# Four written-out instruction orders replaced by one order spread by estimated cost

## The diff under test

The four written orders go, and `braid` gets another meaning. One order `ORDER_F` is put together by small functions. Its `+` numbers are shares, not counts: each unit has an estimated cost, the sum of all costs of the plan is dealt out in proportion to the `+` numbers, and as many units are put at a `+` as its share pays for. The same `ORDER_F` is spread over the plan of passes 1 and 7, over that of passes 2 to 6 and over that of pass 8. Two amendments follow: pass 1 gets `C0` to `C13` behind every fourth D, and in passes 2 to 6 the token `Rb0` is put behind the last D of the first expert (`D 7`).

```
-ORDER_1 = (
...
-ORDER_STEADY = (
-    "+1 f0 +3 r2x r2 +2 f1 +2 f1x +9 f2 f2x A0 +1 Rx0 +2 Ra0 +5 Rb0 +2 Rc0 +4 Zx0 +5 A1 +1 Z0 +1 Rx1 +1 Ra1 +1 Rb1 +7 "
-    "Rc1 +1 Zx1 Z1 +3 f5 f5d +1 g5 +4 f6 +2 f6x +2 Q0 +1 Q1 Qx0 +1 Qx1 +5 Q2 Q3 Qx2 Qx3 X +2 K0 +8 T0 Tx0 K1 +3 T1 +1 "
-    "Tx1 +2 m0 +1 m1 +1 m2 +4 j0 N0 Nx0 +1 Sa0 E0 +2 Sb0 +2 Wa0 Wb0 Sa1 +1 E1 +3 Sb1 +1 Wa1 +1 V0 +1 Wb1 +1 Sa2 E2 +2 "
-    "Sb2 Wa2 +2 V1 Wb2 Sa3 E3 +1 Sb3 Wa3 V2 +1 Wb3 +2 K2 +1 V3 O0 T2 Tx2 +1 K3 +3 T3 +3 Tx3 +2 m3 +1 m4 +1 m5 +1 j1 "
-    "+2 N1 Nx1 +2 Sa4 E4 +1 Sb4 +3 Wa4 Wb4 Sa5 E5 +2 Sb5 +2 Wa5 V4 +1 Wb5 +1 Sa6 E6 +1 Sb6 +1 Wa6 +3 V5 Wb6 +1 Sa7 +1 "
-    "E7 +2 Sb7 Wa7 V6 +2 Wb7 +5 V7 O1 +3 f13 f13x +5 g13 b0 +6 y0 b1 +1 b1x +2 r1").split()
...
+def heads_order(b):
+
+    tokens = []
+    for q in range(HEADS // GROUP):
+        n = b * (HEADS // GROUP) + q
+        tokens += ["Sa%d" % n, "E%d" % n, "+2.6", "Sb%d" % n, "Wa%d" % n, "+2.6"]
+        if q:
+            tokens.append("V%d" % (n - 1))
+        tokens += ["Wb%d" % n, "+3"]
+    if b == 0:
+        tokens[-1:-1] = ["K2"]
+    return " ".join(tokens + ["+2", "V%d" % (b * (HEADS // GROUP) + HEADS // GROUP - 1)])
+
+
+def maxima_order(b):
+    return " ".join("m%d +1.5" % (b * 3 + q) for q in range(3))
+
+
+def keys_order(b):
+    if b == 0:
+        return ("Q0 Q1 +2 Qx0 Qx1 +3.5 Q2 Q3 +1.5 Qx2 Qx3 +5 X +1.3 K0 +5 T0 Tx0 K1 +4 T1 Tx1 +4.5")
+    return "T2 Tx2 K3 +4 T3 Tx3 +5"
+
+
+ORDER_F = " ".join((
+    "f0 +5 r2x r2 +8 f1 +2.5 f1x +3 f2 +3 f2x A0 +8 Rx0 +3 Ra0 +3.5 Rb0 +6 Rc0 +6 Zx0 A1 +7 Z0 Rx1 +3 Ra1 +3.5 Rb1 +6 Rc1 +5 Zx1 Z1",
+    "+2 f5 +3 f5d +6 g5 +4 f6 +2 f6x +3.5", keys_order(0), maxima_order(0), "j0 +2 N0 +1 Nx0 +1.5", heads_order(0),
+    "+1.5 O0 +1", keys_order(1), maxima_order(1), "j1 +2 N1 +1 Nx1 +1.5", heads_order(1),
+    "+1.5 O1 +3 f13 +2 f13x +3 g13 +2 b0 +6 y0 +1 b1 +2 b1x +4 r1 +1.5")).split()
...
+def cost(unit):
+    if unit[0] == "I":
+        return 0.65 * UPS[unit[1]][1]
+    return {"U": 1.3, "D": 1.3, "G": 2.6, "O": 1.0}[unit[0]]
...
     def braid(self, order):
 
-        tokens, n = [], 0
+        total = sum(float(o) for o in order if o[0] == "+")
+        work = sum(cost(u) for u in self.units)
+        tokens, n, given, seen = [], 0, 0.0, 0.0
         for o in order:
-            if o[0] == "+":
-                tokens += self.units[n:n + int(o)]
-                n += int(o)
-            else:
+            if o[0] != "+":
                 tokens.append(o)
+                continue
+            seen += float(o)
+            while n < len(self.units) and given + cost(self.units[n]) / 2 < work * seen / total:
+                given += cost(self.units[n])
+                tokens.append(self.units[n])
+                n += 1
         return tokens + self.units[n:]
...
-        ORDER_B1, ORDER_B = PLAN_B.braid(ORDER_1), PLAN_B.braid(ORDER_7)
-        ORDER_BC, ORDER_CC = PLAN_BC.braid(ORDER_STEADY), PLAN_CC.braid(ORDER_LAST)
+        ORDER_B, ORDER_BC, ORDER_CC = (plan.braid(ORDER_F) for plan in (PLAN_B, PLAN_BC, PLAN_CC))
+
+        ORDER_B1 = list(ORDER_B)
+        for n in range(len(C_PIECES)):
+            ORDER_B1.insert(ORDER_B1.index(("D", 4 * n + 2)) + 1, "C%d" % n)
+
+        ORDER_BC.remove("Rb0")
+        ORDER_BC.insert(ORDER_BC.index(("D", HC0 - 1)) + 1, "Rb0")
```

More of the change, by code:

```diff
@@ L895 @@
 BIAS = ((0, 0), (0, 1), (1, 0), (0, 2), (2, 0), (1, 1))
-ORDER_1 = (
[6 rows of a table removed]
-    "+1 b1x +2 r1").split()
-ORDER_STEADY = (
[5 rows of a table removed]
-    "E7 +2 Sb7 Wa7 V6 +2 Wb7 +5 V7 O1 +3 f13 f13x +5 g13 b0 +6 y0 b1 +1 b1x +2 r1").split()
-ORDER_7 = (
[5 rows of a table removed]
-    "+2 V6 Wb7 +2 V7 +1 O1 +2 f13 +1 f13x +1 g13 +1 b0 +4 y0 b1 +1 b1x +2 r1").split()
-ORDER_LAST = (
[5 rows of a table removed]
-    "+1 g13 +1 b0 +3 y0 +1 b1 +1 b1x +2 r1").split()
+def heads_order(b):
[20 more added lines that the diff above has]
+    "+1.5 O1 +3 f13 +2 f13x +3 g13 +2 b0 +6 y0 +1 b1 +2 b1x +4 r1 +1.5")).split()
 UPS = {"e2_l1": (None, KC, HC), "e0_up": (None, KC, HC), "e2_l2": ("e2_l1", HC, HC),
```

## The program it belongs to

```
h = W_E[x] * 16
h = h + rwkv_block(layernorm(h))        # time mix (a scan) and channel mix
h = h + moe0(layernorm(h))              # 8 experts, 256 -> 1024 (gelu) -> 256, top 2 of 8, all 8 computed
h = h + rwkv_time_mix(layernorm(h))     # a stabilized scan over 256 steps
h = h + attention(rms(h)) ; h = h + moe1(rms(h))   # 16 heads of 16; 4 unlike experts, top 2 of 4, all 4 computed
```

## Baseline

| pass | plan | order before |
|---|---|---|
| 0 | 64 U, 64 D | `ORDER_0`, not touched |
| 1 | 64 U, 64 D | `ORDER_1` with the tokens `C0` to `C13` (splitting of `moe1` weights) |
| 2 to 6 | 64 U, 64 D and one tile of `moe1`: 170 units with the I, G and O | `ORDER_STEADY` |
| 7 | 64 U, 64 D | `ORDER_7` |
| 8 | two tiles of `moe1` | `ORDER_LAST` |
| 9 | one tile of `moe1` | the plan alone |

### Profiler output for the unedited kernel

How to read it: one execution, slowest core, us unless ns; L and a number is a source line. 1 busy time by engine, 2 the same in 40 slices (tenths; PEclk the granted TensorE clock), 3 DMA queues, 4 the chain that set the end, 5 groups by cost and what they waited for, 6 DMA issues and landing times.

```text
span 2860.6 us, 54670 instructions
## 1 busy us (share of the span) xinstructions
PE 2673.2 (93%) x21701; PEld 1823.7 (64%) x22016; DVE 1909.9 (67%) x4037; ACT 1849.1 (65%) x2879; POOL 364.6 (13%) x408
## 2 busy tenths in 40 slices
PE   4999889988999999999999999999999989997888
PEld 2666656655666677667766776677667756653665
DVE  5888856577767566756675657565766575656764
ACT  3777666655766776667666767676767666764734
POOL 4666530000010001000100010001000100010000
PEclk8999999999999999999999999999999999999999
DMA  2011145433332222222322232222221221210002
GB/s 68 23 30 31 46 162 208 147 132 111 129 124 75 84 72 97 94 77 71 102 92 74 79 101 77 89 79 97 80 91 65 82 81 60 75 36 25 27 27 81
DMA packets 59612, 235.86 MB, mean 82 GB/s; under 512 B 6696, under 2 KB 25184, under 8 KB 40800
## 3 DMA queue, kind: packets, MB, share of 16 engines
q1 hardware_dynamic: 57824, 228.14, 23.1%
q0 software_dynamic: 1536, 4.20, 0.5%
HBM read 200.57 MB, written 31.72 MB: 81 GB/s over the span
## 4 chain that ended last, share of the span: by engine, by line
PE 63%; DVE 10%; ACT 7%; issue 3%; DMA 1%; POOL 1%; DVEq 0%; ACTq 0%; SPq 0%
PE c_down L2433 18%; PE up L2418 18%; PE up L2165 11%; PE c_down L2490 4%; PE c_front L2174 2%; ACT g L1680 2%; DVE c_lo L2070 2%; PE c_front L2187 1%; ACT L1680 1%; PE c_front L2300 1%; PE c_front L2304 1%; DVE c_mx L1934 1%; PE c_front L2165 1%; ACT c_room L1569 1%; PE c_front L2259 1%
## 5 line engine op out<-in xcount | busy, mean ns | idle before, releaser
L2070 DVE TENSOR_TENSOR c_lo<-g,c_hi 128x512 bf16<-128x512 f32 x720 | 487.3, 691 | 295.5 <-ACT c_hi L1682 281.4
L1680 ACT ACTIVATE g<-up,b 128x512 f32<-128x512 f32 x508 | 347.6, 684 | 443.1 <-PE up L2418 426.7
L1682 ACT ACTIVATE c_hi<-g 128x512 bf16<-128x512 f32 x688 | 433.2, 630 | 24.3 <-PEq L139 2.7
L2433 PE MATMUL c_down<-ring,c_hi 128*128 128x256 bf16 x2048 | 350.4, 274 | 13.9 <-DVE c_lo L2070 6.4
L2433 PE MATMUL c_down<-c_ring,c_hi 128*128 128x256 bf16 x2048 | 350.7, 274 | 7.6 <-DVE c_lo L2070 7.5
L2418 PE MATMUL up<-xT,c_ring 128*128 128x512 bf16 x1438 | 349.8, 380 | 7.0 <-ACT g L1680 1.7
L2418 PE MATMUL up<-xT,ring 128*128 128x512 bf16 x1413 | 344.3, 381 | 8.5 <-ACT g L1680 2.3
L2433 PE MATMUL c_down<-c_ring,c_lo 128*128 128x256 bf16 x1024 | 280.8, 274 | 0.0
L2433 PE MATMUL c_down<-ring,c_lo 128*128 128x256 bf16 x1024 | 280.2, 274 | 0.0
L2433 PEld LDWEIGHTS c_down<-ring,c_hi 128*128 128x128 bf16 x2048 | 197.7, 98 | 74.9 <-issue 11.1
L2433 PEld LDWEIGHTS c_down<-c_ring,c_hi 128*128 128x128 bf16 x2048 | 198.6, 98 | 64.6 <-issue 11.2
(11 more groups left out here) (404 smaller groups left out, 5672.6 us busy)
## 6 DMA issues: line engine op xcount, KB each, us to landing
ring<-kept_dense SPq DMA_DIRECT2D x56, 1024.0 KB, 4.8
c_ring<-kept_dense SPq DMA_DIRECT2D x56, 1024.0 KB, 4.8
c_ring<-kept_experts SPq DMA_DIRECT2D x57, 512.0 KB, 3.3
room<-in_WB SPq DMA_DIRECT2D x16, 1024.0 KB, 6.9
c_ring<-kept_experts SPq DMA_DIRECT2D x23, 384.0 KB, 3.4
kept_dense<-ring SPq DMA_DIRECT2D x8, 1024.0 KB, 4.8
kept_dense<-c_ring SPq DMA_DIRECT2D x8, 1024.0 KB, 4.8
c_ring<-in_WC SPq DMA_DIRECT2D x9, 512.0 KB, 4.8
```

The costliest lines, as they stand in the source:

```text
L1680: act.activation(g[:, h % 4, :], ub[n % 2][:, :], ACT.Gelu, bias=bias).then_inc(g_ready.sem, 1)
L1682: act.activation(hi14[:, a, :], g[:, h % 4, :], ACT.Copy).then_inc(hi_ready.sem, 1)
L2070: dve.tensor_tensor(lo14[:, a, :], g[:, h % 4, :], hi14[:, a, :], ALU.subtract).then_inc(lo_ready.sem, 1)
L2433: m = pe.matmul(bank, (hi14, lo14)[xp][:, a, s * P:(s + 1) * P], r[:, wp, o + KC * P:o + CHUNK], start=(k == 0 and n == 0 and s % 2 == 0), ...
```

## Timing with the edit

Change in run time: +3.1%.

| | before | after |
|---|---|---|
| median | 2861.3 us (4 runs) | 2950.8 us (2948.5 to 2953.5, 4 runs) |
| ratio | | 1.0311, 95% interval 1.0293 to 1.0330 |
| span of the profiled execution | 2860.6 us | 2950.4 us |

The change makes the kernel 89.5 us slower. The forecast was 2930 us, a loss of 67, with 2880 to 2960 as its range.

What follows compares the result with a forecast made beforehand. PE was taken to bound the kernel, busy 286.5 of 290.0 us in a steady pass. New PE waits summed to 13.46 us a pass, times five 67.3, added to 2862.3: about 2930 us, range 2880 to 2960.

Steps and rivals of the forecast that it cites:

- a): At `e2_l1:2`: f1's transposes no longer lie between r2x's table loads and this unit; wait grows about 1.0 us a pass.
- c): At U15, behind the scan's second Exp: Rb0 goes behind D7 and a `taken` on DVE; 1.5 us a pass.
- e): At `e3_down:0`: X moves ahead of U26's gelu on ACT, whose bank is needed; PE waits 2.5 us a pass.
- f): At `e2_l4:0`: K0 now stands on DVE ahead of the `taken` that frees its accumulators; 0.9 us a pass.
- g): At Sb1 and Sb3: one unit behind Sa, with another unit's gelu first on ACT; 2.06 us a pass more.
- i): At Sa4, behind Nx1 and a gelu, and m3 to m5, behind DVE's gate operations: 0.8 us a pass.
- ceiling of 17.5 us: Steady passes: PE idles 3.5 us a pass, so reordering could win at most 17.5 us in all.
- Absorption: Steady passes: one PE wait shortens the next; half the sum, 6.7 us a pass, about 2896 us; chance 0.15.
- All that pass 7 shows: Pass 7's extra idle time recurs in each steady pass: 22.25 us a pass, 2974 us; beyond 2960, with the clock: 0.08.
- Faster: Steady passes: the four named waits get covered and none comes instead: -7.8 us, 2855 us; chance 0.05.
- no change: Whole kernel: time moves by less than 5.7 us (0.2%), 1.1 us a pass; chance 0.06.
- The clock: Steady passes: PE's clock falls, 1.84 us each; two a pass 2948 us, four 2966; beyond 2960, with pass 7's rival: 0.08.

Runs made afterwards that it cites:

- e2_l1: Not a run: a code name for units of PE work in the steady passes; no kernel or measured time belongs to it.
- e3_down: Not a run: a code name for PE work in the steady passes, whose :0 takes the bank of U26's gelu; no measured time.
- e2_l4: Not a run: a code name for PE work in the steady passes, whose :0 needs accumulators freed behind D23; no measured time.
- e2_l3: Not a run: a code name for units of PE work in the steady passes, taken as twice a U's work; no measured time.
- first part: Kernel before, with only f0 to f2 at the new order's unit positions in passes 2 to 6: 2883.9 us beside 2864.1, ratio 1.0075.
- second part: Kernel before, with only f2x to f6x at the new order's unit positions in passes 2 to 6: 2899.7 us beside 2864.1, ratio 1.0129.
- fourth part: Kernel before, with only Sa1 to K2 at the new order's unit positions in passes 2 to 6: 2896.8 us beside 2864.1, ratio 1.0115.
- third part: Kernel before, with only Q0 to Wb0 at the new order's unit positions in passes 2 to 6: 2888.2 us beside 2864.1, ratio 1.0088.
- first half: Changed order from f0 to Wb0, order of the kernel before from Sa1 on, in passes 2 to 6: 2914.3 us, ratio 1.0179.
- second half: Order of the kernel before from f0 to Wb0, changed order from Sa1 on, in passes 2 to 6: 2913.0 us, ratio 1.0185.

## Afterwards

### Why the prediction was right in direction and short in size

The mechanism held: the three other passes are the same program, nothing is added, and five steady passes grow by separate waits of PE. Step by step, idle time a pass from the list of waits, less the waits of before in the complete trace:

| step | forecast | seen | |
|---|---|---|---|
| a) e2_l1:2 | 1.0 | 0.9 | at the O ahead of it, 0.82, ended by a load of its weights |
| b) f2 | 1.4 | 1.44 | |
| c) U15 | 1.5 | 0.8 | 1.28 new, but both old waits (0.49) go, not one |
| d) Q2, Q3 | 0.8 | 0.76 | |
| e) `e3_down:0` | 2.5 | 2.53 | |
| f) `e2_l4:0` | 0.9 | 0.4 | |
| g) Sb1, Sb3 | 2.06 | 1.5 | 1.06 and 0.97 a wait, not 1.28 |
| h) T3 | 0.9 | 0.58 | |
| i) Sa4, m3 to m5 | 0.8 | 0.40 | and 1.1 without a bracket |
| j) U55 | 1.2 | 1.20 | |
| k) g13 | 0.4 | 0.42 | |
| not foreseen | 0 | 2.1 | f5 0.66, the unit behind V4 0.48, r1 0.40, N1 0.38, Q0 0.20 |

Sum: 13.46 against 13.0. That the sums lie so close is in part luck: the steps that were foreseen make 10.9, and 2.1 came at places that the prediction doesn't name. The 22 us that the forecast was short come from what isn't in the brackets. The mis-sized term is the sum itself: it took a wait's price to be its idle time, and each costs 0.16 to 0.17 more (2.6 us a pass); then the brackets too short to show (1.1), the clock (0.7) and some 0.7 that no row names. A sign of the prediction failed with it: PE busy was to stay at 2673 us and is 2713.9. In the complete traces, 22.5 us of this rise lie in passes 2 to 6; another 11.6 are what the trace before lacks there (1432.5 against 1444.1). For the same reason the ceiling of 17.5 us was too high: five times 1.2, or 6 us, could be won in the steady passes.

Step e) can be read off ACT's timeline after, beside the earlier trace rows:

```profile
1574.68 0.69 ACT L1694 ACTIVATE g<-up,b 128x512 f32<-128x512 f32 x1 [2.36 <-PE up L2432]
...
1575.93 0.58 ACT L1602 ACTIVATE room<-c_front 128x512 f32<-128x512 f32 x1
...
1578.41 0.60 ACT L1602 ACTIVATE room<-c_front 128x512 f32<-128x512 f32 x1 [0.87 <-DVE c_inv L1906]
...
1581.22 1.28 ACT L1613 ACT_TABLE_LOAD   x1
...
1584.14 0.69 ACT L1694 ACTIVATE g<-up,b 128x512 f32<-128x512 f32 x1
```

U25's gelu, Qx2, the gap of 0.87, Qx3, `e2_l3:3`'s gelu (1579.91), X, U26's gelu: 1574.68 to 1584.83 is 10.15 us; the forecast had 10.3. From the load at 1581.22 to the gelu at 1584.14 it is 2.92 us, which two loads of 1.28 and the Sqrt's 0.31 fill. By the Trainium skill, "ScalarE: Activation LUTs", section "What ACT_TABLE_LOAD costs", which puts a drain of about 1380 ns beside each load, some 2.8 us more would lie there, an estimate; the trace disagrees with that drain as it did before.

Step a) had the place wrong. The prediction left the weight loads out because SP's queue isn't touched. The loads do stand where they stood, but the O whose weights arrive last had f1's 1.04 us ahead of it before and has them no more; it waits 0.82 for them, and `e2_l1:2` has its old small wait left. The size was right. The first part alone shows the same wait (4.1 us in five).

**The rivals.** Absorption: the halves and the parts show the waits of the change at the same size with or without the others. All that pass 7 shows: at Q2, T3 and f5 it waits 1.74, 1.72 and 3.23, here 0.36, 0.58 and 0.65, so the longer filler counts. Faster, and no change: the waits of the earlier trace rows at U15 did go, but more came. The clock is the one that holds a part of the truth. Behind `e3_down:0`, the five steady passes in the windows view:

```profile
968.00:974.00 6.00, 3.83 (x38) 2.70 (x39) 5.90 (x16) 4.91 (x8) 0.00 (x0) 1.00 0.31 132
1275.50:1281.50 6.00, 3.63 (x36) 2.49 (x37) 5.90 (x16) 4.91 (x8) 0.00 (x0) 1.00 0.36 150
1583.50:1589.50 6.00, 4.37 (x26) 2.95 (x27) 5.86 (x17) 4.38 (x7) 0.00 (x0) 0.72 0.29 122
1891.00:1897.00 6.00, 3.47 (x16) 1.78 (x16) 5.46 (x15) 4.86 (x9) 0.00 (x0) 0.72 0.40 164
2200.00:2206.00 6.00, 3.64 (x36) 2.50 (x37) 5.90 (x16) 4.92 (x8) 0.00 (x0) 1.00 0.33 137
```

The same wait of 2.53 us brings a fall in two of five passes; each costs (1 - 0.72) x 6.0 = 1.7 us. None of the other waits of a pass, 1.3 us at most, does. So 3.4 us of the 90 are the clock's. The Trainium skill, "TensorE: Matmul & The Clock Gate", section "A second HAM failure mode: psum-queue depth-cycling", tells of frequent micro-idles of PE that make the clock oscillate. This trace shows falls only behind the one longer wait; some nineteen shorter ones a pass left the granted clock at 1.00.

### What to carry to other kernels

Between in-order engines a schedule is a set of distances: count, for each token, the work that its consumer's engine has ahead of it against the work ahead of the producer, other tokens' included. Here the waits that were counted came out within 0.7 us each; those that were missed were at places that it hadn't counted, so count every one. Don't swap a stretch of one tuned order into another without looking at the joins: three of six such hybrids lost 2.1 to 6.0 us a pass there, two of them more than in the stretch itself. To a wait's idle time add what the profile books as busy at its edge, here 0.16 to 0.17 us each. Look for the gain where the idle time is: the passes outside the steady ones gave 20.8 us, though some of their waits only moved on. And count the matmul records against the weight loads before reading idle time off a trace.

### What the runs showed that was not expected

In the steady passes no wait of 1.3 us or less brought the clock down, and above that the length of the wait alone doesn't decide it. The 3.75 us at Q0 did in five of five passes of the second part, the 2.32 at T2 in five of five of the fourth. The 2.53 at `e3_down:0` did in two of five in the change, three in the third part and four in the first half. The 2.05 at Sb1 did in two of five in the second half and in none in the fourth part, and the 2.10 of the first part in none. What else decides is open. And a matmul of 512 columns that is followed at once takes 0.216 us to the start of the next; the same one ahead of a wait is booked with 0.38 (1.89 - 7 x 0.216).
